# Moving the addition of the rotary queries' swapped halves from VectorE to GpSimd in a decoder layer

## The chip, the cores and the metric

One Trainium2 chip; the kernel runs on one of its cores. The metric is the device time of one execution in microseconds (us). The profile takes one execution and shows every instruction of TensorE (PE for matmuls, PEld for weight loads), VectorE (DVE), ScalarE (ACT), GpSimd (POOL) and the DMAs that SyncE (SP) issues.

## The reference, cut to what matters

The layer adds three parts to `x` (32 x 64 x 256, float32): a causal self-attention, a latent cross-attention with rotary positions, and a feed-forward product with ternary weights. The change is in the cross-attention:

```
q_c    = q @ W_dq
q_nope = q_c @ W_uq            # 16 heads of 128
q_rope = q_c @ W_qr            # 16 heads of 64
q_rope = _rope(q_rope)         # [x1*cos - x2*sin, x1*sin + x2*cos]
scores = (q_nope . k_nope + q_rope . k_rope) * scale
scores = where(good, scores, NEG)
attn   = softmax(scores)
out    = (attn . v) @ W_o
```

## The kernel before, in words

The 2048 tokens are 16 tiles of 128. Stage A (`step_a`) does the self-attention and writes its result to a DRAM buffer; stage B (`step_b`) reads it back and does cross-attention and feed-forward. Both are software pipelines: `sweep` calls a step function for i = -2 to 19, and in step i each engine works on tiles at different depths: the rotary queries of tile i+1, scores and softmax of tile i, the weighted values and output product of tile i-1, the layer norm and quantisation of tile i-2, the feed-forward result of tile i-3. The order of the instructions on each engine is written out by hand in that engine's `step_b`, and engines meet through semaphores only: each instruction waits, in order, for the counts that it needs. `p` is the parity that picks one of two buffers.

The rotary part goes as follows. TensorE makes the queries' rotary parts in PSUM (`queries`, L949). VectorE multiplies them by a cosine table into `qq` and by a signed sine table into `q_sin` (`rope_queries`, L1263). SyncE then issues four DMAs that copy `q_sin` to `q_sw` with the halves of each head swapped over the partitions (`swap_halves`, L411); each counts 16 on `q_swapped`. An add of `q_sw` onto the rotary half of `qq` (`add_rope`, L1269) closes the rotation and counts on `b_q_rot`. Two things wait for `b_q_rot`: the scores of that tile on TensorE (`scores_b`, L970), and the swap DMAs of the next tile, because `q_sw` has one buffer only.

The softmax of a tile is spread over three engines: mask (L1246) and row maximum (L1170) on VectorE, `submax` (L290) on GpSimd, the exponential (L555) on ScalarE, `sums` (L1174) and reciprocals (L1178) on VectorE, `normalise` (L297) on GpSimd, and transposes (L982) on TensorE. GpSimd also raises variances to the power -1/2 for the layer norms (`inverse_root`, L448 and L450; `inverse_rms`, L484), adds the bias (`biased`, L472) and adds the feed-forward result (`add_feed_forward`, L479). TensorE's product of the weights with the values (`weigh_b`, L998) waits for the mask of the next tile, since it overwrites the same PSUM banks.

The keys of stage B are made in four groups at its start. VectorE rotates groups 0 and 1. GpSimd rotates groups 2 and 3 in step -1, in its own `rope_keys` (L494, L497), the last of which waits for ScalarE to have copied the fourth group:

```
                if i == -1:

                    eng.wait_ge(b_rstd, 3)
                    eng.wait_ge(k_rot, 2)
                    rope_keys(2)
                    rope_keys(3)
                if live(i) and not last(i):
                    normalise(eng, i, p, N, b_rec, b_pt_ps, 2, b_norm)
```

VectorE's step_b ends in quantisation of tile i-2 (`quantise`, L1285 to L1298), `add_rope` of tile i+1, `sums` and reciprocals of tile i. TensorE needs the quantised tile (`turn_quantised`, L1036) between the two halves of its output product (`project_b`, L1025).

Of the kernel before, what the change touches and what calls it, by code (L numbers as in the profile page):

```python
# [29 lines left out]
ALU = mybir.AluOpType  # L30
# [13 lines left out]
def live(t):  # L44

    return 0 <= t < NT
# [10 lines left out]
def last(t):  # L57

    return t == NT - 1
# [12 lines left out]
def nth(t, p):  # L72

    return 8 * (t - p + 2)
# [9 lines left out]
def decoder_layer(nc, x, ctx_t, seg, w_qkv_t, w_out_t, w_kvc, w_kvc_t, w_dq, w_uq_t, w_qr,  # L84
                  w_uk_t, w_kr, w_uv_t, w_o, w_ff, b_ff, ident_c, causal_c, parity_c,
                  cos_c, sin_c, sin_q_c, kidx_c, x1_dram, out):
    with ExitStack() as ctx:
        def sb(name, shape, dt=F32):
            return ctx.enter_context(nc.sbuf_tensor(name, shape, dt))

        def sem(name):
            return ctx.enter_context(nc.semaphore(name))
# [37 lines left out]
        qq = sb("qq", [P, 2, 2, HP, P])  # L130
# [46 lines left out]
        q_sw = sb("q_sw", [P, HP, P])  # L177
# [57 lines left out]
        b_q_ps, b_q_lat, b_q_parts, b_q_rot = (sem(s) for s in ("b_q_ps", "b_q_lat", "b_q_parts", "b_q_rot"))  # L235
        q_swapped = sem("q_swapped")
# [49 lines left out]
        def submax(eng, t, p, width, maxed, exped, done, half=None):  # L286
            eng.wait_ge(maxed, t + 1 + (half == 1))
            need(eng, exped, t - 1)
            some = half_heads(half)
            eng.tensor_tensor(heads_in(sd, p, width, half), heads_in(sm, p, width, half),  # L290
                              mx[:, p, some, None].to_broadcast([P, some.stop - some.start, width]), ALU.subtract).then_inc(done, 1)
# [147 lines left out]
        @block.gpsimd  # L439
        def _(eng):  # L440
            eng.memset(ones[:, :], 1.0).then_inc(fills, 1)
            eng.memset(neg_half[:, :], -0.5).then_inc(fills, 1)
            eng.memset(ln_eps[:, :], LN_EPS).then_inc(fills, 1)
            eng.wait_ge(fills, 3)
            def inverse_root(t, p, mean, mvt, vet, var, rt, done):

                eng.wait_ge(mean, t + 1)
                eng.tensor_tensor(vet[:, p, :], mvt[:, p, 1:2], ln_eps[:, :], ALU.add).then_inc(var, 1)  # L448
                eng.wait_ge(var, t + 1)
                eng.tensor_tensor(rt[:, p, :], vet[:, p, :], neg_half[:, :], ALU.pow).then_inc(done, 1)  # L450

            def step_a(i, p):
                if live(i):
                    submax(eng, i, p, L, a_max, a_exp, a_diff)
                if i == -2:
                    inverse_root(0, p, a_mean, mv, ve, a_var, rstd, a_rstd)
                if live(i + 3):
                    inverse_root(i + 3, 1 - p, a_mean, mv, ve, a_var, rstd, a_rstd)
                if live(i):
                    normalise(eng, i, p, L, a_rec, a_pt, 1, a_norm)  # L460
                if i == NT:

                    eng.wait_ge(seg_made, 1)
                    eng.tensor_tensor(window[:, :, :], kidx[:, None, :].to_broadcast([P, NT, N]),
                                      seg_f[:, :, None].to_broadcast([P, NT, N]), ALU.subtract).then_inc(window_steps, 1)

            sweep(step_a)

            def biased(t, p):
                eng.wait_ge(c_x2, t + 1)  # L470
                need(eng, c_out, t - 1)
                eng.tensor_tensor(x2b[:, p, :], x2[:, p, :], bias_b[:, :], ALU.add).then_inc(c_x2b, 1)  # L472

            def add_feed_forward(t, p):
                eng.wait_ge(c_ffs, t + 1)
                eng.wait_ge(c_x2b, t + 1)
                if live(t - 2):
                    eng.wait_ge(out_done[p], nth(t - 2, p))
                eng.tensor_tensor(res[:, p, :], ffs[:, p, :], x2b[:, p, :], ALU.add).then_inc(c_out, 1)  # L479

            def inverse_rms(t, p):
                need(eng, c_xq, t - 1)
                eng.wait_ge(c_vq, t + 1)
                eng.tensor_tensor(rq[:, p, :], vq[:, p, :], neg_half[:, :], ALU.pow).then_inc(c_rq, 1)  # L484

            def rope_keys(g):

                done = 3 * (g - 2)
                eng.wait_ge(k_out, g + 1)
                own, other = kall[KVC:, 0, GT * g:GT * (g + 1), :], k_sw[KVC:, g % 2, :, :]  # L490
                for part, table in ((own, cos_t), (other, sin_t)):
                    rot = part.rearrange("p t (b k) -> p (t b) k", b=BPT)
                    need(eng, k_pool, done)
                    eng.tensor_tensor(rot, rot, table[KVC:, None, :].to_broadcast([R, GT * BPT, N]), ALU.mult).then_inc(k_pool, 1)  # L494
                    done += 1
                eng.wait_ge(k_pool, done)
                eng.tensor_tensor(own, own, other, ALU.add).then_inc(k_pool, 1)  # L497
                eng.wait_ge(k_pool, done + 1)
                eng.sem_inc(k_rot, 1)

            def step_b(i, p):
                if i == -2:
                    inverse_root(0, p, b_mean, mv, ve, b_var, rstd, b_rstd)
                if live(i - 2):
                    inverse_root(i - 2, p, c_mean, mv3, ve3, c_var, rstd3, c_rstd)
                    if last(i):
                        submax(eng, i, p, N, b_max, b_exp, b_diff, 0)
                    inverse_rms(i - 2, p)
                    if last(i):
                        normalise(eng, i, p, N, b_rec, b_pt_ps, 2, b_norm, 0)  # L510
                    biased(i - 2, p)
                if live(i - 3) and not last(i - 3):
                    add_feed_forward(i - 3, 1 - p)
                if live(i) and not last(i):
                    submax(eng, i, p, N, b_max, b_exp, b_diff)
                if live(i + 3):
                    inverse_root(i + 3, 1 - p, b_mean, mv, ve, b_var, rstd, b_rstd)
                if i == -1:

                    eng.wait_ge(b_rstd, 3)  # L520
                    eng.wait_ge(k_rot, 2)
                    rope_keys(2)
                    rope_keys(3)
                if live(i) and not last(i):
                    normalise(eng, i, p, N, b_rec, b_pt_ps, 2, b_norm)

            eng.wait_ge(in_ffn_w, 32)
            sweep(step_b)

        @block.scalar  # L530
# [585 lines left out]
        def _(eng):  # L1116
# [147 lines left out]
                                             table[:, None, :].to_broadcast([P, HP, N]), ALU.mult)  # L1264
                final.then_inc(b_q_parts, 1)

            def add_rope(t, p):
                eng.wait_ge(q_swapped, 64 * (t + 1))
                eng.tensor_tensor(qq[:, p, 1, :, :], qq[:, p, 1, :, :], q_sw[:, :, :], ALU.add).then_inc(b_q_rot, 1)  # L1269

            def residual_b(t, p):
                eng.wait_ge(b_y_ps, t + 1)
                need(eng, c_x2b, t - 1)
# [68 lines left out]
            def step_b(i, p):  # L1342
                if i >= NT - 1:
                    step_end(i, p)
                    return

                if i == -2:
                    statistics(0, p, xall[:, 0, :], x1_in[p], nth(0, p), stat, mv, b_stat, b_mean, b_xh)
                if live(i - 2):
                    residual_b(i - 2, p)  # L1350
                    statistics(i - 2, p, x2[:, p, :], c_x2, i - 1, stat3, mv3, c_stat, c_mean, c_h)
                if live(i + 1):
                    rope_queries(i + 1, 1 - p, 0)
                if live(i - 3):
                    finish(i - 3, 1 - p)
                if live(i + 2):
                    standardise(i + 2, p, xall[:, i + 2, :], mv, rstd, xh, b_rstd, b_xt_ps, i + 1, b_xh)
                if live(i - 2):
                    standardise(i - 2, p, x2[:, p, :], mv3, rstd3, h3, c_rstd, c_ssq, i - 3, c_h)
                if live(i + 1):  # L1360
                    rope_queries(i + 1, 1 - p, 1)
                if live(i):
                    mask_b(i, p)
                    row_max(i, p, N, b_masked, b_max)
                if live(i + 3):
                    statistics(i + 3, 1 - p, xall[:, i + 3, :], x1_in[1 - p], nth(i + 3, 1 - p), stat, mv, b_stat, b_mean, b_xh)
                if live(i - 2):
                    largest(i - 2, p)
                    quantise(i - 2, p)
                if i in (-2, -1):  # L1370
                    rope_keys(i + 2)
                if i == -2:
                    window_b()
                if live(i + 1):
                    add_rope(i + 1, 1 - p)
                if live(i):
                    sums(i, p, N, b_exp, b_sum)
                    reciprocals(i, p, b_sum, b_rec)
# [56 lines left out]
```

## Time and profile before

| what | value |
|---|---|
| time, median of 2 runs | 365.54 us (362.9 to 368.19) |
| the profiled execution's own time | 362.19 us |
| its span, first to last instruction | 360.4 us |
| TensorE busy (matmuls) | 325.8 us, 90% |
| VectorE busy | 281.5 us, 78% |
| GpSimd busy | 173.4 us, 48% |
| ScalarE busy | 161.3 us, 45% |
| mean granted TensorE clock | 0.973 of full speed |

"Busy" is the time in which an engine's datapath worked; the share is of the span. The 1.8 us between span and time lie outside the first and last instruction. Stage A fills about the first 130 us, stage B the rest; steady steps of stage B run from about 167 us to 329 us.

### The profile page before, as it was taken

What the parts mean: (1) busy time and instruction counts of PE and PEld (TensorE: products, weight loads), DVE (VectorE), ACT (ScalarE), POOL (GpSimd) and SP (SyncE); (2) the same over time, 40 slices, a digit from 0 to 9 for tenths busy, and PEclk for the clock granted to TensorE, in tenths of its full rate; (3) what the DMA queues carried; (4) which work ended last, traced back from release to release, by engine and by line L of the source; (5) the groups of instructions that cost most, each with busy time, mean ns of one, the idle gap of its engine ahead of it and who ended that gap; (6) DMA issues with size and microseconds to landing.
All of it is one profiled execution on the core that took longest, in us unless ns stands there. A gap on an engine that the chain in (4) does not pass through costs nothing.

```text
span 360.4 us, 14269 instructions
## 1 busy us (share of the span) xinstructions
PE 325.8 (90%) x5980; PEld 274.5 (76%) x5980; DVE 281.5 (78%) x584; ACT 161.3 (45%) x359; POOL 173.4 (48%) x221
## 2 busy tenths in 40 slices
PE   7889799999998988969999999999999999999681
PEld 6778577778786745959889888988888898887550
DVE  0289957867775348797999999999988999997854
ACT  1254443444443475433553364356336435633441
POOL 1154434444433325746565556566555656554432
PEclk9699989999999999999999999999999999999896
DMA  4431444444441115353330232133123213311000
GB/s 119 141 70 35 121 101 140 117 112 151 105 137 38 42 51 128 76 124 71 73 86 21 76 90 54 40 89 90 32 62 89 60 34 75 75 31 46 16 18 29
DMA packets 21808, 27.61 MB, mean 77 GB/s; under 512 B 7472, under 2 KB 17264, under 8 KB 21744
## 3 DMA queue, kind: packets, MB, share of 16 engines
q1 hardware_dynamic: 21246, 26.54, 28.4%
q8 instruction: 48, 0.79, 0.9%
q10 hardware_dynamic: 498, 0.15, 0.2%
q14 instruction: 16, 0.13, 0.1%
HBM read 12.53 MB, written 4.19 MB: 46 GB/s over the span
## 4 chain that ended last, share of the span: by engine, by line
PE 59%; DVE 15%; issue 9%; ACT 6%; DMA 5%; POOL 4%; SPq 1%; DVEq 0%; POOLq 0%; ACTq 0%
PE bank L1025 13%; PE bank L949 10%; PE bank L771 6%; PE quad L970 6%; PE quad L998 3%; PE quad L806 3%; DMA q_sw<-q_sin 3%; PE quad L982 3%; PE bank L787 2%; PE quad L822 2%; PE bank L936 2%; DVE q_sin L1263 2%; DMA xall<-x 2%; PE bank L833 2%; DVE xh L1157 2%
## 5 line engine op out<-in xcount | busy, mean ns | idle before, releaser
L297 POOL TENSOR_TENSOR pn<-pe,ri 128x512 f32<-128x512 f32 (+1 forms) x32 | 46.4, 1449 | 57.3 <-DVE ri L1178 57.3
L290 POOL TENSOR_TENSOR sd<-sm,mx 128x512 f32<-128x512 f32 (+1 forms) x32 | 46.4, 1450 | 45.7 <-DVE mx L1170 45.7
L1025 PE MATMUL bank<-wvo,ctxo 128*128 128x256 f32 x256 | 62.9, 394 | 1.9 <-ACT ctxo L661 1.6
L1025 PEld LDWEIGHTS bank<-wvo,ctxo 128*128 128x128 f32 x256 | 47.4, 194 | 8.5 <-ACT ctxo L661 2.3
L970 PE MATMUL quad<-kall,qq 64*64 64x64 f32 x2048 | 34.2, 220 | 2.8 <-issue 2.8
L682 ACT ACTIVATE hsq<-late 128x256 f32<-128x256 f32 x16 | 6.7, 418 | 66.9 <-DVE late L1157 66.9
L771 PE MATMUL bank<-xt,wqkv 128*128 128x128 f32 x256 | 35.7, 297 | 0.6 <-ACT xt L543 0.6
L970 PEld LDWEIGHTS quad<-kall,qq 64*64 64x64 f32 x2048 | 31.8, 135 | 5.1 <-issue 3.5
L771 PEld LDWEIGHTS bank<-xt,wqkv 128*128 128x128 f32 x256 | 32.5, 206 | 2.6 <-ACT xt L543 1.2
L949 PE MATMUL bank<-qct,wq_latent 96*128 96x128 f32 x256 | 33.9, 275 | 0.0
L448 POOL TENSOR_TENSOR ve<-mv,ln_eps 128x1 f32<-128x1 f32 x48 | 11.6, 242 | 46.3 <-DVE mv L1152 46.3
L1174 DVE TENSOR_REDUCE rs<-pe 128x16 f32<-128x512 f32 (+2 forms) x33 | 30.2, 915 | 4.3 <-ACT pe L555 4.0
L949 PE MATMUL bank<-qct,wq_rope 96*128 96x128 f32 x256 | 31.4, 276 | 0.4 <-ACT qct L656 0.4
L1170 DVE TENSOR_REDUCE mx<-sm 128x16 f32<-128x512 f32 (+2 forms) x33 | 30.7, 929 | 1.1
L949 PEld LDWEIGHTS bank<-qct,wq_latent 96*128 96x128 f32 x256 | 31.1, 192 | 0.4 <-issue 0.4
L949 PEld LDWEIGHTS bank<-qct,wq_rope 96*128 96x128 f32 x256 | 30.1, 192 | 1.2 <-ACT qct L656 0.6
L555 ACT ACTIVATE pe<-sd 128x512 f32<-128x512 f32 (+1 forms) x33 | 27.1, 820 | 8.1 <-POOL sd L290 8.0
L450 POOL TENSOR_TENSOR rstd<-ve,neg_half 128x1 f32<-128x1 f32 x48 | 28.7, 598 | 3.8
L1269 DVE TENSOR_TENSOR qq<-qq,q_sw 128x1024 f32<-128x1024 f32 x16 | 20.6, 1288 | 5.5 <-DMA q_sw<-q_sin 5.5
L1149 DVE BATCH_NORM_STATS2 stat<-xall 128x6 f32<-128x256 f32 x32 | 13.4, 418 | 14.1 <-DMA xall<-x 8.5
L1164 DVE TENSOR_TENSOR sm<-quad,causal 128x512 f32<-128x512 f32 x16 | 11.0, 686 | 17.0 <-PE quad L806 17.0
L651 ACT ACTIVATE pt<-quad 128x512 f32<-128x512 f32 x32 | 17.3, 594 | 14.7 <-PE quad L982 14.6
(122 smaller groups left out, 630.2 us busy)
## 6 DMA issues: line engine op xcount, KB each, us to landing
q_sw<-q_sin SPq DMA_DIRECT2D x64, 128.0 KB, 2.3
x_dram<-x SPq DMA_DIRECT2D x16, 128.0 KB
qq<-w_o SPq DMA_DIRECT2D x4, 512.0 KB, 5.4
xall<-x_dram SPq DMA_DIRECT2D x16, 128.0 KB, 2.4
out<-res SPq DMA_DIRECT2D x16, 128.0 KB, 2.1
xall<-x SPq DMA_DIRECT2D x15, 128.0 KB
kall<-kall SPq DMA_DIRECT2D x8, 128.0 KB, 2.3
wqkv<-w_qkv_t SPq DMA_DIRECT2D x3, 256.0 KB, 6.7
```

Of the source, the lines that this page charges most:

```text
L290: eng.tensor_tensor(heads_in(sd, p, width, half), heads_in(sm, p, width, half), mx[:, p, some, None].to_broadcast([P, some.stop - some.sta ...
L297: eng.tensor_tensor(heads_in(pn, p, width, half), heads_in(pe, p, width, half), ri[:, p, some, None].to_broadcast([P, some.stop - some.sta ...
L450: eng.tensor_tensor(rt[:, p, :], vet[:, p, :], neg_half[:, :], ALU.pow).then_inc(done, 1)
L555: eng.activation(heads_in(pe, p, width, half), heads_in(sd, p, width, half), ACT.Exp, scale=scale).then_inc(done, 1)
L651: eng.activation(pt[:, p, 512 * s:512 * s + 512], quad[:, s, :], ACT.Copy).then_inc(b_pt, 1)
L771: final = eng.matmul(dst[:, f, :], wqkv[:, k, (f0 + f) * P:(f0 + f + 1) * P], xt[:, p, k, :], start=k == 0, stop=k == KT - 1)
L949: final = eng.matmul(bank[g][:, h * P:(h + 1) * P], w[:, 4 * g + h, :], qct[:, p, :], start=True, stop=True)
L970: final = eng.matmul(quad[64 * b:64 * b + 64, 2 + s, N * h:N * h + N], qq[rows[s], p, part, h, 64 * b:64 * b + 64], kall[rows[s], s ^ part ...
L1025: final = eng.matmul(b_y, ctxo[:, p, h, :], wvo[:, h, :], start=h == 0, stop=h == HP - 1)
L1170: eng.tensor_reduce(mx[:, p, half_heads(half)], heads_in(sm, p, width, half), AX.X, ALU.max).then_inc(done, 1)
L1174: eng.tensor_reduce(rs[:, p, half_heads(half)], heads_in(pe, p, width, half), AX.X, ALU.add).then_inc(done, 1)
L1269: eng.tensor_tensor(qq[:, p, 1, :, :], qq[:, p, 1, :, :], q_sw[:, :, :], ALU.add).then_inc(b_q_rot, 1)
```

## The change

`add_rope` is taken out of VectorE's program and put, unchanged, into GpSimd's: behind `submax` of tile i, the layer norm's `inverse_root` of tile i+3 and (in step -1) the rotation of key groups 2 and 3, and ahead of `normalise` of tile i. It waits for the same count of `q_swapped` and counts on the same `b_q_rot`. Nothing else is changed.

```
             sweep(step_a)
 
+            def add_rope(t, p):
+                eng.wait_ge(q_swapped, 64 * (t + 1))
+                eng.tensor_tensor(qq[:, p, 1, :, :], qq[:, p, 1, :, :], q_sw[:, :, :], ALU.add).then_inc(b_q_rot, 1)
+
             def biased(t, p):
...
                     rope_keys(2)
                     rope_keys(3)
+                if live(i + 1):
+                    add_rope(i + 1, 1 - p)
                 if live(i) and not last(i):
                     normalise(eng, i, p, N, b_rec, b_pt_ps, 2, b_norm)
 
...
-            def add_rope(t, p):
-                eng.wait_ge(q_swapped, 64 * (t + 1))
-                eng.tensor_tensor(qq[:, p, 1, :, :], qq[:, p, 1, :, :], q_sw[:, :, :], ALU.add).then_inc(b_q_rot, 1)
-
...
                 if i == -2:
                     window_b()
-                if live(i + 1):
-                    add_rope(i + 1, 1 - p)
                 if live(i):
                     sums(i, p, N, b_exp, b_sum)
                     reciprocals(i, p, b_sum, b_rec)
```

## Rows read from the trace of the kernel before

**Rows 1.** Stretch: us; busy PE, PEld, DVE, ACT, POOL; clock, DMA share, GB/s.

```profile
229.00:241.45 12.45, 12.45 (x213) 11.01 (x212) 11.78 (x25) 6.06 (x13) 7.23 (x9) 1.00 0.27 66
```

**Rows 2.** Waits, all engines, 190 to 330 us: total, times, longest.

```profile
PE quad L998 <- DVE sm L1246: 0.8, 2, 0.5
```

**Rows 3.** Timeline of a steady step: start us, duration us, engine, line, instruction.

```profile
236.11 1.90 POOL L290 TENSOR_TENSOR sd<-sm,mx 128x1024 f32<-128x1024 f32 x1 [0.81 <-DVE mx L1170]
...
238.29 0.61 POOL L450 TENSOR_TENSOR rstd<-ve,neg_half 128x1 f32<-128x1 f32 x1
...
238.53 0.29 DVE L1298 TENSOR_SCALAR xq<-hc 128x256 bf16<-128x256 f32 x1
238.74 1.22 DVE L1269 TENSOR_TENSOR qq<-qq,q_sw 128x1024 f32<-128x1024 f32 x1
...
241.37 0.42 DVE L1274 TENSOR_TENSOR late<-bank,xall 128x256 f32<-128x256 f32 x1
...
241.45 1.90 POOL L297 TENSOR_TENSOR pn<-pe,ri 128x1024 f32<-128x1024 f32 x1 [2.56 <-DVE ri L1178]
...
243.27 1.92 PE L970 MATMUL quad<-kall,qq 64*64 64x64 f32 x116
...
243.58 0.55 POOL L450 TENSOR_TENSOR rstd<-ve,neg_half 128x1 f32<-128x1 f32 x1
...
244.45 0.41 DVE L1157 TENSOR_SCALAR late<-late,mv,rstd 128x256 f32<-128x256 f32 x1
```

**Rows 4.** Groups of instructions by line and shape: busy us, mean ns of one.

```profile
L472 POOL TENSOR_TENSOR late<-late,bias_b 128x256 f32<-128x256 f32 x16 | 11.7, 729 | 0.0
```

**Rows 5.** The same view for VectorE.

```profile
L1269 DVE TENSOR_TENSOR qq<-qq,q_sw 128x1024 f32<-128x1024 f32 x16 | 20.6, 1288 | 5.5 <-DMA q_sw<-q_sin 5.5
```

**Rows 6.** Timeline of the start of stage B.

```profile
141.93 2.29 DVE L1269 TENSOR_TENSOR qq<-qq,q_sw 128x1024 f32<-128x1024 f32 x1 [1.52 <-DMA q_sw<-q_sin]
...
146.70 2.09 PE L970 MATMUL quad<-kall,qq 64*64 64x64 f32 x128
...
148.94 1.23 DVE L1246 TENSOR_TENSOR sm<-quad,window 128x1024 f32<-128x1024 f32 x1
...
149.05 1.27 POOL L497 TENSOR_TENSOR kall<-kall,k_sw 64x512 f32<-64x512 f32 x1
...
151.49 1.90 POOL L290 TENSOR_TENSOR sd<-sm,mx 128x1024 f32<-128x1024 f32 x1 [1.18 <-DVE mx L1170]
...
156.29 1.90 POOL L297 TENSOR_TENSOR pn<-pe,ri 128x1024 f32<-128x1024 f32 x1 [1.09 <-DVE ri L1178]
```

**Rows 7.** Timeline of TensorE and clock around a pause in stage A.

```profile
45.33 0.39 PE L822 MATMUL quad<-pt,vs 32*32 32x64 f32 x28 [1.89 <-issue]
...
47.25 1.09 PE L806 MATMUL quad<-kx,qt 32*32 32x64 f32 x64 [0.25 <-DVE ot L1196]
...
54.66 0.84 PE L806 MATMUL quad<-kx,qt 32*32 32x64 f32 x64 [0.30 <-DVE ot L1196]
```

**Rows 8.** Busy time and granted clock of two us behind that pause.

```profile
48.00:50.00 2.00, 2.00 (x37) 1.83 (x18) 1.59 (x3) 0.00 (x0) 0.41 (x2) 0.50 0.36 109
```

**Rows 9.** Timeline of steps 13 (first row) and 14, the last with an addition.

```profile
314.94 1.23 DVE L1269 TENSOR_TENSOR qq<-qq,q_sw 128x1024 f32<-128x1024 f32 x1 [0.51 <-DMA q_sw<-q_sin]
...
322.02 2.41 SPq L411 DMA_DIRECT2D q_sw<-q_sin  x4
...
324.45 1.90 POOL L290 TENSOR_TENSOR sd<-sm,mx 128x1024 f32<-128x1024 f32 x1 [0.81 <-DVE mx L1170]
...
325.44 1.06 DVE L1293 TENSOR_SCALAR hr<-hc,xsr 128x256 f32<-128x256 f32 x1
...
326.54 0.29 DVE L1295 TENSOR_SCALAR hc<-hr 128x256 f32<-128x256 f32 x1
...
327.31 0.27 PE L1036 MATMUL bank<-ident_b,xq 128*128 128x128 bf16 x2
```

**Rows 10.** DMA issues of the page: KB each, median us from issue to landing.

```profile
q_sw<-q_sin SPq DMA_DIRECT2D x64, 128.0 KB, 2.3
```

More of the change, by code:

```diff
@@ L467, in _, with add_rope @@
             sweep(step_a)
+            def add_rope(t, p):
+                eng.wait_ge(q_swapped, 64 * (t + 1))
+                eng.tensor_tensor(qq[:, p, 1, :, :], qq[:, p, 1, :, :], q_sw[:, :, :], ALU.add).then_inc(b_q_rot, 1)
             def biased(t, p):
@@ L523, in step_b @@
                     rope_keys(3)
+                if live(i + 1):
+                    add_rope(i + 1, 1 - p)
                 if live(i) and not last(i):
@@ L1265, in rope_queries @@
                 final.then_inc(b_q_parts, 1)
-            def add_rope(t, p):
-                eng.wait_ge(q_swapped, 64 * (t + 1))
-                eng.tensor_tensor(qq[:, p, 1, :, :], qq[:, p, 1, :, :], q_sw[:, :, :], ALU.add).then_inc(b_q_rot, 1)
             def residual_b(t, p):
@@ L1373, in step_b @@
                     window_b()
-                if live(i + 1):
-                    add_rope(i + 1, 1 - p)
                 if live(i):
```

## The prediction, as it was put on record

> **What bounds the kernel now.** The first view to read is busy time by engine in a single steady step of stage B, because the page's shares mix stages with different limits. There TensorE is busy for 12.45 of 12.45 us at full granted clock, VectorE for 11.78 and GpSimd for 7.23 [rows 1]. The second is the list of who waited for whom: in the 140 us from 190 to 330, TensorE waited for VectorE twice, 0.8 us in all [rows 2]. So the steady step is TensorE's own work. VectorE is nearly as full, but it is not what a step waits for. The third is the timeline, read for what each engine does just before something that TensorE needs. Here the reader is to look for the idle stretches of GpSimd, into which the addition must fit, and then for the places where the pipeline fills and empties, since there no other work covers a late result.
>
> **What is removed.** VectorE loses 16 additions of 1.288 us mean, 20.6 us [rows 5]. In a steady step that gains nothing: the next thing on VectorE behind sums and reciprocals is the residual at 241.37, and it can't go earlier, because its input is TensorE's output product, which ends at about that time. What VectorE gains is idle time. The relief is worth something only where VectorE made TensorE late, at most the 0.8 us of [rows 2]. I take 0.5 back.
>
> **What the addition costs on GpSimd.** The trace has no plain 128x1024 addition there. Its nearest rows are 729 ns for 256 elements [rows 4] and 1.27 us for 512, the rotation of keys [rows 6], hence 0.54 for 256 more, and 1.27 + 2 x 0.54 = 2.35 us for 1024. The lower bound is the 1.90 us of the softmax operations [rows 3], of the same size but with a broadcast operand; the upper is twice the 512-element row, 2.54. I take 2.35, the straight line through the two rows that have no broadcast, as this addition has none.
>
> **A steady step: nothing.** GpSimd finishes the variance at 238.29 + 0.61 = 238.90 and sits idle for 2.56 us until the reciprocals release normalise at 241.45 [rows 3]. The addition would run from 238.97 to 241.32 and normalise would start at 241.37, not later than before. The scores that need the sum start at 243.27 [rows 3], 1.9 us behind it. Behind normalise the next due item is the variance that VectorE uses at 244.45; it is ready at 243.58 + 0.55 = 244.13 [rows 3], 0.3 to spare. So the slot holds an addition of up to 2.56 - 0.07 + 0.3 = 2.8 us, and above that each step grows one for one. With 2.35 the cover is 0.45 us. The DMAs are due in time: the fourth swap is issued some 1.8 us behind the first and lands 2.3 later [rows 10], about 4.1 behind the end of the sine products, at 237.9. What is queued behind the new wait on GpSimd is normalise alone, whose own input comes later.
>
> **The first addition: +6.1 us.** In step -1 the new place is behind the rotation of key groups 2 and 3. VectorE added tile 0 at 141.93 to 144.22 [rows 6]; GpSimd ends its last key addition at 149.05 + 1.27 = 150.32 [rows 6], so tile 0 is added from 150.4 to 152.8. TensorE's scores of tile 0 started at 146.70 [rows 6]; they now start at 152.82, 6.1 later, and nothing covers that: mask, maximum, softmax and all later work of TensorE in its program stand behind them. The mask followed at 148.94 [rows 6], 0.15 behind the scores' end since VectorE was still busy; it now comes at once, so 6.0 remain there. The swaps of tile 1 on SyncE also move to 152.8, as they wait for the same count, but land by 157.
>
> **The second: +0.3.** From submax to normalise of tile 0 took 156.29 - 151.49 = 4.80 [rows 6]. The new sequence on GpSimd is 1.90 + 0.8 of variance + 2.35 + 0.1 = 5.15, or 0.35 more, and VectorE's next standardisation waits for normalise to end. After this TensorE is full and carries the shift on: 6.3.
>
> **The clock: +1.2.** TensorE would now be idle for 6 us ahead of the scores. Behind a pause of 1.89 us in stage A [rows 7] its granted clock stood at 0.50, 1.2 GHz instead of 2.4 [rows 8], and a score group took 1.09 us where 0.84 is usual [rows 7], a factor of 1.3. Scores of tile 0 took 2.09 [rows 6]. Bounds are nothing (no fall) and a doubling, 2.1 for these scores alone; at 1.3 it would be 0.6. These scores have larger tiles, so I take the middle, 1.2.
>
> **The last two: +3.3.** In steps 13 and 14 no variance stands between submax and the addition. In step 14 submax runs until 326.35, and VectorE's hr, started at 325.44, takes 1.06 us and ends at 326.50 [rows 9]: it waited for GpSimd. In the same way the first addition on VectorE took 2.29 instead of 1.22 [rows 3, 6]. If the addition follows submax at once (its input has landed by 322.02 + 1.8 + 2.3 = 326.1, [rows 9, 10]), then hc, issued at 326.54 [rows 9], is held until 328.7. TensorE's transposition of the quantised tile, at 327.31 [rows 9], sits in the middle of its output product and comes at about 329.4: +2.1. Step 13 is alike, but the transfer was late in this execution: VectorE waited 0.51 for it, until 314.94 [rows 9]. As late again it costs nothing and gives that 0.5 back; with the usual landing of 2.3 it costs up to the 2.1 of step 14. I take 1.2, nearer the usual. In a steady step the variance of 0.61 lets xq, at 238.53, go first [rows 3].
>
> The section "Who interferes with whom" of the Trainium skill's page "SBUF — State Buffer" states this as a rule: an instruction of VectorE in a two-port mode, tensor_scalar among them, or with two SBUF inputs excludes a GpSimd one, and the one issued first holds the ports to its end. The row of hr agrees; with the rule the last two additions cost what stands above, without it nothing. The section "Elementwise — side-by-side cycle accounting" of "GPSIMD Engine Reference" has 4497 ns for a 2048-element addition; half of it, an estimate of 2.25 us, would also fit the slot, and would take 0.1 off the start.
>
> **Sum.** 6.3 + 1.2 - 0.5 + 3.3 = +10.3 us on the profiled execution's 362.19 (span 360.4 and 1.8 around it): 372.5. That execution is 3.3 below the median of the two runs, 365.54, and near the lower of them, 362.9. Against it the forecast is 2.8% longer, against the median 1.9%.
>
> **The rivals.**
> 1. *Only the start costs.* The held operations at the end are other ones than those that wait (hr did, hc and xq never met GpSimd in this trace), or VectorE gets in first. Then 362.19 + 6.3 + 1.2 - 1.0 (step 13 gives back 0.5 too) = 368.7. For it: no row shows hc held. Against: the same kind of instruction as hr.
> 2. *The slot is too small and GpSimd becomes the bound.* Were the addition 3.2 us (held up by VectorE as the first VectorE addition was, 2.29 in place of 1.22 [rows 3, 6]), each of 13 steady steps would grow 0.4: 5 us more, 377.7. It decides from 2.8 us on. Against: only reductions run on VectorE in those 2.4 us, and normalise is never slower than 1.90.
> 3. *VectorE is the hidden bound (faster).* If TensorE's full busy time were partly modelled, and its cadence really set by VectorE's 11.78 of 12.45 us, the relief of 1.14 a step over 13 steps would give 14.8 back: 362.19 + 10.8 - 14.8 = 358.2. It decides once VectorE's relief gets past 0.8 us a step. Against: TensorE's waits for VectorE are 0.8 in 140 us [rows 2], and the residual on VectorE starts when TensorE's product ends.
> 4. *The start is absorbed.* Scores of tile 0 late by 6, but later waits at the filling (for swaps, 1.2 to 1.5 each) vanish: 365 to 366. Against: those waits are on VectorE and the new chain on GpSimd is longer, not shorter.
>
> **How the numbers follow.** My forecast 0.45, rival 1 0.28, rival 2 0.12, rival 3 0.06, rival 4 0.09. The range leaves out the third and reaches from the upper end of the fourth, 366, to the second's 377.7, say 378. About 2% is what a measurement of this kernel tells from no change; 2% of 362.19 is 7.2, so 369.4 divides. Above it: all of my forecast and of rival 2 and a little of rival 1, 0.60. Faster by over 2% is the lower part of rival 3 alone, 0.03. The rest is 0.37.
>
> **What the profile after would show.** Scores of tile 0 at about 152.8, right behind the first addition on GpSimd, and a clock at 0.50 near it; additions of 2.35 on GpSimd with normalise following at once; a step of 12.4 us as before with VectorE busy for some 10.6 of it; hc or xq taking over 2 us in step 14, and TensorE waiting for xq. I am wrong if the scores of tile 0 start before 150, if steady steps leave 12.4, or if the transposition in step 14 doesn't wait.

## The result, and the profile after

The changed kernel takes 372.59 us (median of 11 runs, 369.49 to 376.06); the kernel before, run beside it, 362.65 us (median of 10, 357.37 to 368.19). The ratio is 1.032, with a 95% interval of 1.0265 to 1.0376: slower, by 9.94 us between the medians. The ratio and its interval leave out the executions more than 1.5% above the fastest of their kernel, while the medians have all of them, so that the two don't agree: 1.032 stands for 11.6 us. The reading below goes by distances between the same two events in both traces.

The profiled execution of the changed kernel took 378.66 us (span 376.9). TensorE's clock had already fallen at 134 to 136 us, ahead of everything that the change touches, and all its times from there on are about 6.7 us later than in the trace of before. So no absolute time of it is compared with one of before, only distances.

The page of after, sections 1 and 2 (busy us by engine; the granted clock in 40 slices), and its group of the new instruction:

```profile
PE 332.9 (88%) x5980; PEld 279.2 (74%) x5980; DVE 266.3 (71%) x568; ACT 161.6 (43%) x359; POOL 207.7 (55%) x237
...
PEclk9899999999999966878999999999999999999996
...
L471 POOL TENSOR_TENSOR qq<-qq,q_sw 128x1024 f32<-128x1024 f32 x16 | 37.9, 2367 | 2.6 <-DMA q_sw<-q_sin 2.5
```

The addition takes 2367 ns on GpSimd against 1288 on VectorE [rows 5]; the straight line through the shapes without broadcast gave 2.35. The clock row has its trough in the slices of 150 to 190 us, where stage B starts.

**The start.** The timeline of after, its start of stage B, to be read beside [rows 6]:

```profile
155.80 1.26 POOL L501 TENSOR_TENSOR kall<-kall,k_sw 64x512 f32<-64x512 f32 x1
157.24 2.34 POOL L471 TENSOR_TENSOR qq<-qq,q_sw 128x1024 f32<-128x1024 f32 x1 [0.18 <-POOL kall L501]
159.68 3.69 PE L976 MATMUL quad<-kall,qq 64*64 64x64 f32 x128 [6.13 <-issue]
163.50 1.23 DVE L1252 TENSOR_TENSOR sm<-quad,window 128x1024 f32<-128x1024 f32 x1 [7.77 <-PE quad L976]
...
171.15 3.40 PE L976 MATMUL quad<-kall,qq 64*64 64x64 f32 x128 [2.69 <-issue]
...
184.72 2.10 PE L976 MATMUL quad<-kall,qq 64*64 64x64 f32 x128
```

The event that both kernels share is the end of the last key addition on GpSimd. Before, it came at 150.32 and the scores of tile 0 had started 3.62 us ahead of it, at 146.70 [rows 6]. After, it comes at 155.80 + 1.26 = 157.06 and the scores start 2.62 us behind it. The order moved them by 6.24 us. All fourteen traces of this case show one of the two: 3.61 to 3.67 us ahead of that event where tile 0 isn't added behind the last key group, 2.61 to 2.67 behind it where it is. Then TensorE is idle for 6.13 us and the same 128 products take 3.69 us where 2.09 is usual [rows 6]. Then a second pause of 2.69, and the scores of tile 1 take 3.40. The windows of after around both show why (us; busy PE, PEld, DVE, ACT, POOL; granted clock, DMA share, GB/s):

```profile
160.00:162.00 2.00, 2.00 (x88) 2.00 (x84) 0.00 (x0) 0.00 (x0) 0.00 (x0) 0.50 0.42 100
...
172.00:174.00 2.00, 2.00 (x85) 2.00 (x84) 2.00 (x3) 0.00 (x0) 0.91 (x1) 0.50 0.03 8
```

The clock stands at 0.50, 1.2 GHz in place of 2.4, behind both pauses. From the scores of tile 0 to those of tile 2 it was 168.81 - 146.70 = 22.11 us before and is 184.72 - 159.68 = 25.04 now: 2.93 more.

**The steady steps.** The timeline of one step of after, to be read beside [rows 3]:

```profile
243.02 2.36 POOL L471 TENSOR_TENSOR qq<-qq,q_sw 128x1024 f32<-128x1024 f32 x1 [0.16 <-DMA q_sw<-q_sin]
...
244.78 0.25 DVE L1184 RECIPROCAL ri<-rs 128x16 f32<-128x16 f32 x1
...
245.33 1.90 POOL L297 TENSOR_TENSOR pn<-pe,ri 128x1024 f32<-128x1024 f32 x1
245.66 0.42 DVE L1276 TENSOR_TENSOR late<-bank,xall 128x256 f32<-128x256 f32 x1 [0.63 <-PE bank L1031]
...
247.56 2.10 PE L976 MATMUL quad<-kall,qq 64*64 64x64 f32 x128
```

Normalise follows the addition at once; the reciprocals that it also needs end at 245.03, 0.30 ahead. The scores start 2.23 us behind normalise's start, where it was 1.82 before [rows 3]: they don't wait for the addition. VectorE has room now, and spends it waiting for TensorE: 0.63 ahead of the residual. The window of a whole step, and the waits from 200 to 330 us:

```profile
241.00:253.40 12.40, 12.40 (x213) 10.96 (x212) 10.40 (x23) 6.07 (x14) 9.21 (x11) 1.00 0.32 76
```

```profile
DVE late L1276 <- PE bank L1031: 6.3, 10, 0.6
...
DVE rs L1180 <- ACT pe L561: 5.0, 9, 0.9
```

VectorE is busy for 10.40 us of a step, GpSimd for 9.21; [rows 1] had 11.78 and 7.23. TensorE's waits for VectorE of [rows 2] are gone from the list, VectorE's for TensorE stand in it. Yet from the scores of tile 2 to those of tile 13 it was 306.48 - 168.81 = 137.67 us before and is 322.38 - 184.72 = 137.66 after. That the two agree to 0.01 is chance: in the thirteen traces other than that of e9 (below) this distance is 136.75 to 138.16, so one trace tells a gain or a loss over the eleven steps only from about 1 us on.

**The end.** The timeline of after, steps 13 (first three rows) and 14, to be read beside [rows 9]:

```profile
328.62 1.06 DVE L1295 TENSOR_SCALAR hr<-hc,xsr 128x256 f32<-128x256 f32 x1
329.71 0.29 DVE L1297 TENSOR_SCALAR hc<-hr 128x256 f32<-128x256 f32 x1
...
331.14 2.35 POOL L471 TENSOR_TENSOR qq<-qq,q_sw 128x1024 f32<-128x1024 f32 x1 [1.62 <-DMA q_sw<-q_sin]
...
342.10 2.40 POOL L471 TENSOR_TENSOR qq<-qq,q_sw 128x1024 f32<-128x1024 f32 x1
342.33 2.33 DVE L1297 TENSOR_SCALAR hc<-hr 128x256 f32<-128x256 f32 x1
344.69 0.29 DVE L1300 TENSOR_SCALAR xq<-hc 128x256 bf16<-128x256 f32 x1
...
345.13 0.27 PE L1042 MATMUL bank<-ident_b,xq 128*128 128x128 bf16 x2 [1.90 <-DVE xq L1300]
```

In step 14 hc, a 0.29 us operation, ends with the addition and takes 2.33, and TensorE's transposition waits 1.90. In step 13 the transfer came late, the addition waited 1.62 for it, and hc was through already. From the scores of tile 13 to those of tile 15 it was 23.03 us before (306.48 to 329.51) and is 24.95 after (322.38 to 347.33): 1.92 more.

But the last stretch gives most of it back. Timelines, TensorE's output product of the last step but one, before and after:

```profile
337.55 5.30 PE L1025 MATMUL bank<-wvo,ctxo 128*128 128x256 f32 x16 [1.59 <-ACT ctxo L661]
```

```profile
354.97 3.72 PE L1031 MATMUL bank<-wvo,ctxo 128*128 128x256 f32 x16 [1.59 <-ACT ctxo L667]
```

And a window inside each, before and after:

```profile
338.00:340.00 2.00, 2.00 (x6) 1.55 (x6) 1.89 (x4) 0.41 (x2) 2.00 (x3) 0.50 0.00 0
```

```profile
357.00:359.00 2.00, 1.69 (x8) 1.14 (x6) 1.83 (x8) 0.00 (x0) 0.99 (x1) 1.00 0.06 22
```

The same 16 products, behind the same wait of 1.59, take 5.30 us with the clock at 0.50 in the one trace and 3.72 with the clock at 1.00 in the other. Up to the last transposition of a quantised tile (355.78 and 372.25) it was 49.30 us from the scores of tile 13 and is 49.87: 0.57 more. The parts of the trace are then 6.24 + 2.93 + 0.57 = 9.7 us. Measured are 9.94 between the medians and 11.6 by the ratio, whose interval reaches from 9.6 to 13.6 us, so the sum isn't confirmed to a tenth. Its last part hangs on how the clock fell in these two traces; the section on the hold at the end prices it at like clock.

### The profile page after: what moved, and what is told of

It is laid out like the page before. It is cut to its first block, busy times and chain, and to the rows that moved or that the text cites. A ratio compares the mean times of both kernels' runs of the same rounds, so it can differ in the third digit from the quotient of the medians.

```text
span 376.9 us, 14269 instructions
## 1 busy us (share of the span) xinstructions
PE 332.9 (88%) x5980; PEld 279.2 (74%) x5980; DVE 266.3 (71%) x568; ACT 161.6 (43%) x359; POOL 207.7 (55%) x237
## 4 chain that ended last, share of the span: by engine, by line
PE 63%; DVE 11%; issue 11%; ACT 5%; POOL 5%; DMA 3%; SPq 0%; DVEq 0%; POOLq 0%; ACTq 0%
PE bank L955 13%; PE bank L1031 12%; PE quad L976 9%; PE bank L777 5%; PE quad L988 4%; DMA xall<-x 3%; PE quad L1004 3%; PE bank L942 3%; PE quad L812 2%; PE quad L884 2%; PE bank L793 2%; PE quad L828 2%; PE bank L839 2%; POOL sd L290 2%; POOL pn L297 1%
## 5 line engine op out<-in xcount | busy, mean ns | idle before, releaser
L1031 PE MATMUL bank<-wvo,ctxo 128*128 128x256 f32 x256 | 61.4, 387 | 1.9 <-ACT ctxo L667 1.6
L976 PE MATMUL quad<-kall,qq 64*64 64x64 f32 x2048 | 37.7, 230 | 9.7 <-issue 9.5
L976 PEld LDWEIGHTS quad<-kall,qq 64*64 64x64 f32 x2048 | 34.9, 144 | 12.3 <-issue 10.7
L471 POOL TENSOR_TENSOR qq<-qq,q_sw 128x1024 f32<-128x1024 f32 x16 | 37.9, 2367 | 2.6 <-DMA q_sw<-q_sin 2.5
L955 PE MATMUL bank<-qct,wq_latent 96*128 96x128 f32 x256 | 35.2, 282 | 0.0
L955 PE MATMUL bank<-qct,wq_rope 96*128 96x128 f32 x256 | 33.1, 285 | 0.4 <-ACT qct L662 0.4
L955 PEld LDWEIGHTS bank<-qct,wq_rope 96*128 96x128 f32 x256 | 31.8, 201 | 1.8 <-issue 1.0
L955 PEld LDWEIGHTS bank<-qct,wq_latent 96*128 96x128 f32 x256 | 32.5, 199 | 0.4 <-issue 0.4
L1269 DVE TENSOR_TENSOR qq<-bank,cos_t 128x512 f32<-128x512 f32 x32 | 21.9, 685 | 11.8 <-PE bank L955 11.7
L488 POOL TENSOR_TENSOR rq<-vq,neg_half 128x1 f32<-128x1 f32 x16 | 8.8, 549 | 29.4 <-ACT vq L691 29.4
```

The source lines that it names most:

```text
L955: final = eng.matmul(bank[g][:, h * P:(h + 1) * P], w[:, 4 * g + h, :], qct[:, p, :], start=True, stop=True)
L976: final = eng.matmul(quad[64 * b:64 * b + 64, 2 + s, N * h:N * h + N], qq[rows[s], p, part, h, 64 * b:64 * b + 64], kall[rows[s], s ^ part ...
L1031: final = eng.matmul(b_y, ctxo[:, p, h, :], wvo[:, h, :], start=h == 0, stop=h == HP - 1)
L1269: final = eng.tensor_tensor(dst.rearrange("p h (b q) -> p (h b) q", b=BPT), src, table[:, None, :].to_broadcast([P, HP, N]), ALU.mult)
```

## The experiments

Each kernel starts from the changed one. A ratio is that to the kernel before on the same chip, with its 95% interval; the kernel before had medians of 359.13 us beside e1 to e4, 361.9 beside e5 to e8 and 360.03 beside e9 to e12, and not the 362.65 that the expectations in us start from. "Distances" are those between the starts of TensorE's score groups, as above: before has 8.20 from tile 0 to 1, 13.91 from 1 to 2, 12.41 from 13 to 14 and 10.62 from 14 to 15; after has 11.47, 13.57, 12.62 and 12.33.

### Which additions cost

The five kernels e1 to e4 and e11 share one edit. VectorE gets its old addition back, at its old place, for the tiles that ON_GPSIMD leaves out, and GpSimd skips those:

```diff
+ON_GPSIMD = range(1, NT)
...
-                if live(i + 1):
+                if live(i + 1) and i + 1 in ON_GPSIMD:
                     add_rope(i + 1, 1 - p)
...
+                if live(i + 1) and i + 1 not in ON_GPSIMD:
+                    add_rope(i + 1, 1 - p)
```

**e1, tile 0 alone back on VectorE** (the diff above).

> The addition of tile 0 goes back to VectorE, all 15 others stay on GpSimd. Theory (the start costs 7.5 of the 10): scores of tile 0 start about 6 us earlier than in the changed kernel, behind the key rows and not behind an addition on GpSimd, no clock at 0.50 there, and the time is 362.7 + 10 - 7.5, so 365 us. Rival (the slot in steady steps is too small, or the end costs most): the start is worth less than 3 us, the time stays at 369 or more.

Measured 364.4 us (363.84 to 365.49, 6 runs), ratio 1.012 [1.0079, 1.016]. So 2.0 of the 3.2% are the first addition's. The first distance is still 9.88: tile 0's scores ran at full clock (2.10 us), but those of tile 1 took 3.69, behind a pause of 3.34. From tile 0 to tile 2 it is 9.88 + 14.57 = 24.45, 2.34 more than before, all of it the second addition's. Both late additions held hc for 2.33 us, and the last distances are 14.12 and 12.01.

**e2, tile 0 alone on GpSimd.**

```diff
+ON_GPSIMD = (0,)
```

> The mirror image: only tile 0 is added on GpSimd, the other 15 on VectorE as before. Theory: 362.7 + 7 (the second addition no longer lengthens tile 0's softmax by 0.3), 369 to 370 us. Rival (the start is absorbed by waits that were there anyway): under 365.

Measured 367.07 us (365.61 to 371.93, 6 runs), ratio 1.0183 [1.0137, 1.0228], 6.6 us. TensorE was idle for 6.12 us ahead of the first scores, which took 3.69; the scores of tile 1 were not late (pause 1.33, 2.09 us long). From tile 0 to tile 2 it is 9.46 + 14.04 = 23.50, 1.39 more than before: that is what the first fall of the clock costs by itself. One addition out of sixteen is more than half of the loss.

**e3, tiles 1 to 13 on GpSimd.**

```diff
+ON_GPSIMD = range(1, NT - 2)
```

> Tiles 1 to 13 on GpSimd, tiles 0, 14 and 15 on VectorE. Theory: neither start nor end is touched and the additions fit the idle stretch of a steady step, so 362 to 363 us, the time of the kernel before within 0.7; the step stays 12.40 us with VectorE idle for about 1 us of it. Rival 2 (slot too small): steps longer than 12.40 and 366 or more. Rival 3 (VectorE is the hidden bound): steps shorter than 12.40 and 355 or less.

Measured 361.43 us (356.93 to 365.41, 12 runs), ratio 1.0064 [1.0018, 1.011]. A small loss, 0.6%, where the sum had nothing but the second addition's 0.3 us. The timeline of e3, and its window behind the pause:

```profile
155.01 2.34 POOL L474 TENSOR_TENSOR qq<-qq,q_sw 128x1024 f32<-128x1024 f32 x1
...
157.46 2.63 PE L979 MATMUL quad<-kall,qq 64*64 64x64 f32 x128 [3.34 <-issue]
160.02 1.97 PE L991 MATMUL quad<-ident,pn 128*128 128x128 f32 x8
```

```profile
160.00:162.00 2.00, 2.00 (x14) 1.98 (x11) 1.97 (x3) 0.60 (x1) 0.00 (x0) 0.50 0.17 37
```

The scores of tile 1 start 0.11 us behind the addition for tile 1, after a pause of 3.34 us (1.66 before), and the clock falls behind it: the transposition of the softmax at 160.02 takes 1.97 us instead of 1.09. From tile 0 to tile 2 it is 9.88 + 13.63 = 23.51, 1.40 more than before, with scores of 2.63 us; where they take the whole 3.69, in e1, it is 2.34.

**e11, tiles 2 to 13 on GpSimd.**

```diff
+ON_GPSIMD = range(2, NT - 2)
```

> Tiles 2 to 13 on GpSimd, tiles 0, 1, 14 and 15 on VectorE. Theory (what was left over when tiles 1 to 13 were on GpSimd is the second addition, that of tile 1, which lets TensorE wait for 3.3 us and its clock fall): the first two scores are 8.2 us apart and the second and third 13.9, as in the kernel before, no clock at 0.50, and the time is that of the kernel before within 0.7, or up to 0.5 shorter. Rival (the additions in steady steps cost a little each): 2 us above before, as with tiles 1 to 13.

Measured 359.84 us (356.41 to 365.46, 12 runs), ratio 1.0003 [0.9962, 1.0044]. The first distances are 8.20 and 13.92 again. So the twelve additions in full steps cost nothing and give nothing back, to within the 0.4% of the interval, and what e3 lost belongs to the second addition. That rests on the distances (1.39 us between e3 and e11 from tile 0 to tile 2), as the two intervals overlap. This is also the version without the three bad places, and it doesn't beat the kernel before.

**e4, tiles 14 and 15 alone on GpSimd.**

```diff
+ON_GPSIMD = (NT - 2, NT - 1)
```

> Only tiles 14 and 15 are added on GpSimd. Theory (hc is held by the addition in step 14, and TensorE waits for it): TensorE's transposition waits some 2 us for xq in step 14, 362.7 + 2 to 3.3, so 365 to 366 us. Rival (the end is free, all is in the start): 362.7 within 0.7.

Measured 363.28 us (362.16 to 366.18, 6 runs), ratio 1.0101 [1.0054, 1.0149], 3.6 us. The timeline of e4 in its step 13, where the changed kernel's own trace had no hold:

```profile
312.69 2.35 POOL L474 TENSOR_TENSOR qq<-qq,q_sw 128x1024 f32<-128x1024 f32 x1
...
312.87 2.33 DVE L1304 TENSOR_SCALAR hc<-hr 128x256 f32<-128x256 f32 x1
```

Here the transfer was in time, hc was held in both steps, and the distances are 14.13 and 12.02, against 12.40 and 10.22 in e11: 3.5 us more. Added up, e2, e3 and e4 make 1.83 + 0.64 + 1.01 = 3.5%, against 3.2% for the whole change.

### How the start costs

**e8, tile 0 added between the key groups 2 and 3** on GpSimd, which then waits until that is done.

```diff
                     rope_keys(2)
+                    add_rope(0, 1 - p)
+                    eng.wait_ge(b_q_rot, 1)
                     rope_keys(3)
-                if live(i + 1):
+                if live(i + 1) and i != -1:
```

> In step -1 GpSimd adds tile 0 between key groups 2 and 3 instead of behind both (with a wait for its end before group 3). Theory (what costs at the start is only that the first addition stands behind the last key group): the addition runs from 145.4 to 147.8, the first scores start at about 147.8, 5 us earlier than in the changed kernel and 1 later than before, the clock doesn't fall, so 372.6 - 6 = 366 to 367. Rival (any addition on GpSimd delays the start by its own slowness, wherever it stands): 370 or more.

Measured 364.64 us (362.61 to 370.63, 6 runs), ratio 1.0116 [1.0049, 1.0182], the same as e1. The timeline of e8:

```profile
142.35 2.35 POOL L471 TENSOR_TENSOR qq<-qq,q_sw 128x1024 f32<-128x1024 f32 x1 [0.18 <-POOL kall L501]
...
146.08 2.09 PE L978 MATMUL quad<-kall,qq 64*64 64x64 f32 x128
```

The addition is done at 144.70, and the scores start 1.38 us later: they don't wait for it. With GpSimd still doing all sixteen additions, the first one costs nothing more if it doesn't stand behind the last key group. It is the order, not the engine. The first distance is 9.88, as in e1, and from tile 0 to tile 2 it is 23.52: the second addition's loss stays.

**e7, 22 idle products on TensorE ahead of the first scores,** so that it is not idle while it waits. They compute nothing that is used.

```diff
                 if t == 0:
                     eng.wait_ge(k_out, NG)
+                    for _ in range(22):
+                        eng.matmul(quad[:, 0, 0:P], ones[:, :], ones[:, :], start=True, stop=True)
+                eng.wait_ge(b_q_rot, t + 1)
```

> The changed kernel, in which TensorE makes 22 products of a constant tile, whose result nobody reads, while it waits for the first addition. Theory (the idle 6 us drop TensorE's clock and lengthen the first scores by 1 to 2 us): the clock stays at 1.00 there, the first scores take 2.1 us instead of up to 3.7, and the time is 1 to 2 us shorter, 371. Rival (the clock costs nothing that counts): 372.6 within 0.5.

Measured 371.53 us (367.26 to 375.13, 6 runs), ratio 1.0259 [1.0172, 1.0345], which does not stand apart from the changed kernel's 1.032. In the timeline of TensorE each of the 22 products counts as two instructions. The timeline of TensorE in e7:

```profile
146.92 5.18 PE L965 MATMUL quad<-ones 128*128 128x128 f32 x44
153.19 2.10 PE L978 MATMUL quad<-kall,qq 64*64 64x64 f32 x128 [1.09 <-POOL qq L471]
163.06 3.69 PE L978 MATMUL quad<-kall,qq 64*64 64x64 f32 x128 [3.09 <-issue]
```

The first scores take 2.10 us, as expected. But the pause of 3.09 ahead of the scores of tile 1 stayed, and now they are the ones that take 3.69.

**e12, idle products ahead of both,** 22 and 12.

```diff
+                for _ in range({0: 22, 1: 12}.get(t, 0)):
+                    eng.matmul(quad[:, 0, 0:P], ones[:, :], ones[:, :], start=True, stop=True)
+                eng.wait_ge(b_q_rot, t + 1)
```

> The changed kernel with 22 idle products of TensorE ahead of the first scores and 12 ahead of the second. Theory (the start costs 6.2 by order and 3 by the clock, in two pauses): the clock stays at 1.00, both score groups take 2.1 us, second and third scores are 13.6 to 13.9 apart instead of 14.5, and the time is 2.5 to 3 us under the changed kernel, 370. Rival (the clock falls all the same, or the idle products get in the way): 371.5 or more.

Measured 366.88 us (365.83 to 369.65, 6 runs), ratio 1.0233 [1.0178, 1.0288], some 0.9% or 3 us below the changed kernel; the ends of the two intervals overlap, so the gain in time is likely rather than sure, and the distances carry the reading. The timeline of TensorE in e12, and the window with the second scores:

```profile
157.71 2.84 PE L965 MATMUL quad<-ones 128*128 128x128 f32 x24
161.23 2.10 PE L978 MATMUL quad<-kall,qq 64*64 64x64 f32 x128 [0.67 <-POOL qq L471]
```

```profile
162.00:164.00 2.00, 2.00 (x98) 1.93 (x91) 2.00 (x3) 0.05 (x1) 0.95 (x1) 1.00 0.12 33
```

The clock stays at 1.00, both score groups take 2.10, and from tile 0 to tile 2 it is 9.94 + 12.34 = 22.28, only 0.17 more than before. So the second addition itself costs 0.17, and the rest of the 2.93 is the clock, fallen twice: about 1.4 for the first fall (e2) and 1.4 for the second. The waits of the order are still there, and they are the 2.3% that remain together with the end.

### How much room the slot has

Three kernels put spare additions on GpSimd behind the one for the queries, in steps 2 to 12; their results are not used.

**e5, 48 columns.**

```diff
                     add_rope(i + 1, 1 - p)
+                if 2 <= i <= 12:
+                    eng.tensor_tensor(spare[:, 0:48], cos_pad[:, 0:48], sin_pad[:, 0:48], ALU.add)
```

> The changed kernel with one more GpSimd addition, 48 columns between two spare tiles, behind add_rope in steps 2 to 12. About 0.2 us of fixed part and 2.1 ns an element give 0.3 us, under the 0.45 that a steady step has to spare by the prediction. Theory: steps of 12.40 us as in the changed kernel, the same time, 372.6 within 1. Rival (GpSimd is already the bound of a step, and each tenth counts): 11 x 0.3 = 3.3 us more, 376.

Measured 374.03 us (371.25 to 380.87, 7 runs), ratio 1.0384 [1.0324, 1.0445]. From tile 2 to tile 13 it is 137.69 us, as after, where growth by 0.3 in each step would have added 3. The ratio's interval overlaps the changed kernel's and by itself decides nothing.

**e6, 256 columns.**

```diff
+                    eng.tensor_tensor(spare[:, 0:256], cos_pad[:, 0:256], sin_pad[:, 0:256], ALU.add)
```

> The same with 256 columns, 0.73 us, past the 0.45 to spare. Theory: each of the 11 steps grows by 0.73 - 0.45 = 0.28 us to 12.68, 3.1 us in all, 375.7. If GpSimd were already the bound: 11 x 0.73 = 8 us more, 380.6. If it had far more to spare than I worked out: 372.6.

Measured 373.04 us (371.39 to 378.87, 6 runs), ratio 1.0347 [1.0282, 1.0412]: the growth that I had priced didn't come. The timeline of GpSimd in e6:

```profile
251.52 1.90 POOL L292 TENSOR_TENSOR sd<-sm,mx 128x1024 f32<-128x1024 f32 x1 [0.81 <-DVE mx L1182]
...
256.58 0.73 POOL L535 TENSOR_TENSOR spare<-cos_pad,sin_pad 128x256 f32<-128x256 f32 x1
...
264.08 1.90 POOL L292 TENSOR_TENSOR sd<-sm,mx 128x1024 f32<-128x1024 f32 x1 [0.81 <-DVE mx L1182]
```

GpSimd's own cycle has grown, to 264.08 - 251.52 = 12.56, 0.16 over TensorE's 12.40. Most of TensorE's steps stay at 12.40, and it shows 12.55 and 12.56 only in late ones (single steps of 12.6 to 13.1 stand in every trace, that of before too). My reading is that between mask and weigh some time is in reserve, and that eleven steps of 0.16 use it up. So the slot has 0.73 - 0.16 = 0.57 to spare, where I had 0.45.

**e9, twice 256 columns.**

```diff
+                    eng.tensor_tensor(spare[:, 0:256], cos_pad[:, 0:256], cos_pad[:, 0:256], ALU.add)
+                    eng.tensor_tensor(spare_2[:, 0:256], cos_pad[:, 0:256], cos_pad[:, 0:256], ALU.add)
```

> As the run with one spare addition of 256 columns, but with two of them, about 1.38 us more on GpSimd in each of steps 2 to 12. In the run with one, GpSimd's own cycle was 12.56 us and TensorE still kept to 12.40 for most steps, so some 0.53 us were to spare. Theory (the slot is finite and then counts one for one): GpSimd's cycle is 12.56 + 0.69 = 13.25, steps grow to 13.2, and over 11 steps less what TensorE has in reserve the time is 6 to 9 us above the changed kernel's 372.6, 379 to 382. Rival (GpSimd's time hardly matters in steady steps): under 375.

Measured 379.14 us (375.8 to 384.01, 6 runs), ratio 1.054 [1.0476, 1.0604], 2.2% above the changed kernel. TensorE's distances are now 12.9 to 13.6, mostly 13.0 to 13.2. The timeline of e9, one step:

```profile
258.06 0.55 POOL L453 TENSOR_TENSOR rstd<-ve,neg_half 128x1 f32<-128x1 f32 x1
...
258.65 0.41 DVE L1169 TENSOR_SCALAR late<-late,mv,rstd 128x256 f32<-128x256 f32 x1 [0.71 <-POOL rstd L453]
...
261.49 1.09 PE L1010 MATMUL quad<-pt,kvn 64*64 64x256 f32 x16 [0.86 <-DVE sm L1258]
...
262.72 1.90 POOL L292 TENSOR_TENSOR sd<-sm,mx 128x1024 f32<-128x1024 f32 x1 [0.81 <-DVE mx L1182]
```

GpSimd isn't full: it waits 0.81 us for VectorE's row maximum here as in the other kernels. What bounds the step is a loop through both engines: submax, variance, addition, the spare ones, normalise and the next variance on GpSimd, then, behind that variance, standardisation, mask and row maximum on VectorE, and submax again. TensorE waits 0.86 for the mask. The spare additions, both of whose inputs are one tile, take 0.61 each and not 0.69, and the loop is then 12.56 - 0.73 + 2 x 0.61 = 13.05, which most distances show. So the addition does lie on a chain with an edge, beyond which each 0.1 us counts; the change stops short of it.

### The hold at the end

**e10, GpSimd waits for VectorE's xq in steps 13 and 14** ahead of the addition.

```diff
+                if i in (NT - 3, NT - 2):
+                    eng.wait_ge(c_xq, i - 1)
                 if live(i + 1):
```

> The changed kernel in which GpSimd, in steps 13 and 14, waits until VectorE has made the quantised tile (xq) before it adds. Theory (the addition holds VectorE's hc for its whole length in step 14, and in step 13 whenever the swapped halves land early enough): hc takes 0.29 us in both steps, TensorE's transposition waits no more, 2 to 3.5 us shorter, 369 to 370.6. Rival (hc is held by something else, such as submax): hc still over 1 us, time as before at 372.6.

Measured 371.27 us (367.62 to 372.58, 6 runs), ratio 1.0332 [1.0264, 1.04]. The gain of 2 to 3.5 us didn't show; against the changed kernel's interval up to 2.7 us could still hide. The timeline of e10 in its step 14, and TensorE's last stretch:

```profile
334.80 0.29 DVE L1299 TENSOR_SCALAR hc<-hr 128x256 f32<-128x256 f32 x1
...
335.50 2.35 POOL L471 TENSOR_TENSOR qq<-qq,q_sw 128x1024 f32<-128x1024 f32 x1 [0.89 <-DVE xq L1302]
...
341.31 0.69 PE L978 MATMUL quad<-kall,qq 64*64 64x64 f32 x29 [1.58 <-issue]
...
346.84 5.41 PE L1033 MATMUL bank<-wvo,ctxo 128*128 128x256 f32 x16 [1.59 <-ACT ctxo L669]
```

The hold is gone in both steps: hc takes 0.29, and the distances are 12.40 and 10.22, 2.3 us less than after. But the scores of tile 15 have a pause of 1.58 (0.39 after), and the output product takes 5.41 us with the clock down (3.72 after). From the scores of tile 13 to the last transposition it is 49.81, against 49.87. The last stretch varies from trace to trace: the product took 3.72 in after, e4, e5, e8, e9 and e12, 5.30 in before, 5.41 in e1, e2, e3, e6, e7 and e10, and 6.73 in e11. The windows have the clock at 1.00 in all of the first group and at 0.50 in all of the others. So traces are to be compared at like clock, from the scores of tile 13 to the last transposition (us):

| hc held in | clock fell at the product | clock stayed |
|---|---|---|
| neither step | 48.60 (e3), 48.88 (e2), 49.30 (before), 49.94 (e11), 49.81 (e10) | - |
| step 13 | 49.96 (e7) | 48.99 (e12) |
| step 14 | 51.15 (e6) | 49.87 (after), 49.96 (e5), 49.67 (e8), 50.77 (e9) |
| both | 52.67 (e1) | 51.32 (e4) |

Down the column with the fallen clock, and against e2 and e3, whose product took 5.41 too, the hold in both steps costs 3.8 to 4.1 us. That in step 14 alone makes 2.3 to 2.6 in e6, of which 0.4 lie ahead of the scores of tile 14, where the load of e6 still acts (e9 has the same in a greater measure): about 2 us. Across, in kernels with the same program at the end, the clock is worth 1.0 us (e7 and e12) and 1.4 (e1 and e4). So the 0.57 of after against before is a hold of about 2 us less a clock that stayed. In e10 the wait for xq takes away most of the hold (49.81 against 52.67), but costs about 1 us against e2 and e3.

What decides the clock there stays open. The program at the end doesn't by itself, since e7 and e12 are the same from tile 2 on, as are e1 and e4 in their last steps. Yet it fell in all five traces without a hold and in three of the nine with one, so that a removed hold may bring the fall with it; with one profile of each kernel that is no more than a hint.

## Why the forecast held, step by step

372.5 was forecast and 372.59 measured, with a chance of 0.60 on slower. The agreement to 0.1 us is luck: three terms of the sum were off by more, and the growth, 10.3 in the forecast, is 9.94 us between the medians and 11.6 by the ratio.

- *What bounds the kernel: right.* TensorE's 12.40 us step stayed, with VectorE down to 10.40. Rival 3, VectorE as the hidden bound, would have taken 14.8 us off the steps; e11 is at 1.0003.
- *The addition's 2.35 us: right* (2.367).
- *The steady step at nothing: right.* 137.66 against 137.67 us over eleven steps, and e11. The cover was given as 0.45; e6 has about 0.57, and the reserve behind it hides 0.16 a step on top. The relief of 0.5 can't be told: the 0.8 us of [rows 2] went away, and the eleven steps are not shorter, but the traces differ by more than that among themselves.
- *The first addition, +6.1: right,* 6.24 in the trace, by the chain as told. e8 shows that the order does it, and e1 and e2 that it is the largest part.
- *The clock at the first scores, +1.2: about right.* The scores themselves took 3.69 - 2.09 = 1.6 more, between the middle that I took and the doubling; from tile 0 to tile 2 the fall alone costs 1.39 (e2).
- *The second addition, +0.3: mis-sized.* This is the term that missed. Its own delay is 0.17 (e12): from submax to normalise of tile 0 it is 153.00 - 148.06 = 4.94 us in e1, 0.14 over the 4.80 before, where the prediction had 5.15. But it stretches a pause of TensorE's from 1.66 to 3.34 us (e3), and the clock falls behind that pause too. It cost 1.40 in e3 and 2.34 in e1, and start and clock together 6.24 + 2.93 = 9.2 where the sum had 7.5. I had asked for the clock only at the longest pause.
- *The last two, +3.3: the mechanism right, the size about right at like clock.* The hold of hc is there to the instruction: 2.33 us, and TensorE's transposition waited 1.90 (forecast 2.1). In step 13 it depends on the transfer, as the forecast said: held in e1, e4, e7 and e12 (14.12 or 14.13 from scores to scores), not in after, e5, e6, e8 and e9. In e7 and e12 it was then step 14 that got away (10.53). At like clock the hold costs about 2 us in step 14 alone and 3.8 to 4.1 in both. The trace of after shows 1.92 and, with a clock that stayed up, 0.57, which the sum had no term for; e4 alone measures 1.01% [0.54, 1.49], 3.6 us. Rival 1, only the start costs, would put e4 at no loss, and its interval excludes that.
- *Rival 2 (slot too small): no,* but e9 shows its edge, one spare addition of 256 columns further on than e6. *Rival 4 (absorbed): no,* e2 alone keeps 6.6 us.

The section "Who interferes with whom" of the Trainium skill's page "SBUF — State Buffer" says that the instruction issued first keeps the shared ports until it is finished. The rows agree: in step 14 hc ended at 344.66 and the addition, issued 0.23 ahead of it, at 344.50; in step 13, where no addition was running when hc was issued, it took 0.29.

The section "Elementwise — side-by-side cycle accounting" of "GPSIMD Engine Reference" in the Trainium skill leads to an estimate of 2.25 us for this addition. The measured 2.367 is 5% above it.

## What to carry to other kernels

An operation moved to an emptier engine cost nothing in the full steps here, as long as the loop that it joined was shorter than TensorE's step; what it cost was decided by what stood ahead of it in that engine's program where the pipeline fills, and by which operation of VectorE it held up where it empties. So read the first two and the last two steps by themselves, ask for every lengthened pause of TensorE whether its clock falls behind it (not only for the longest), check whether an operation of GpSimd in front of a short, awaited one of VectorE holds it for its own whole length, and compare traces only where the clock was the same. Here four of sixteen additions, the second of them through the clock, made all of the 3.2%.

## What the hardware showed beyond that

- Ahead of the scores of tile 1 a pause of TensorE of 2.26 to 3.35 us was followed by a clock of 0.50 and scores of 2.63 to 3.69 us in place of 2.10, in nine traces. Pauses of 1.33 to 1.67 at the same place were not, in four.
- Filling one pause with idle products moved the fall to the next one (e7: 3.69 us there); filling both removed it (e12).
- An output product of 16 instructions behind the same wait of 1.59 us took 3.72 us in six traces, with the clock at 1.00, and 5.30 to 6.73 in eight, with the clock at 0.50; the same end of a program had it both ways.
